# Two matmul stages of a small-head attention, cut for 32x64 and 64x32 parts of the array

### What does this kernel compute?

```
q, k, v = x @ Wq.T, x @ Wk.T, x @ Wv.T          # (32, 64, 512) -> 16 heads of 32
beta    = minimum(cond, 4.0)                      # one number for each sequence
scores  = (q * beta) @ k^T / sqrt(32)             # per sequence and head: 64 x 64
scores  = where(causal, scores, lowest)
attn    = softmax(scores)
out     = (attn @ v, heads joined) @ Wo.T
x = x + ffn(out)      # table-coded weights, silu(gate) * up, down
x = x + second layer  # adapters, selected rows, a second attention and a gated MLP
```

### What does the change do?

The keys are copied once, as they are, into kT. A score matmul takes one head: 32 rows (the features of the head), 64 queries and 64 keys, on parts of 32x64; the four heads of a feature block go to four PSUM banks. That makes 64 matmuls of 64 columns where there were 32 of 128 columns. The two sequences of a pair now lie side by side along the free dimension, and two heads share the 128 partitions. The transposed probabilities hold no zero blocks, so probT is copied whole, in two copies per pair instead of four, and is no longer cleared at the start. Attending takes one sequence and one head: 64 rows, 32 outputs, 64 columns, on parts of 64x32, again 64 matmuls instead of 32. Scale and mask become four VectorE passes of 128x512 instead of two of 128x1024, as beta now belongs to a sequence of the free dimension. The output parts are copied per sequence of a pair, after all attending of the chunk.

```diff
@@ scores
-                for e in range(KD):
+                for half in range(KD // 2):
                     for b in range(BC):
-                        j, t = b % 2, b // 2
-                        for r in range(2):
-                            rows = slice(64 * r, 64 * r + 64)
-                            at_col = (e % 2) * 256 + t * P
-                            mm = nc.tensor.matmul(PS[64 * j:64 * j + 64, 2 * r + e // 2, at_col:at_col + P],
-                                                  qT[rows, e, b * S:(b + 1) * S], kbd[rows, e, b, :], start=True,
-                                                  stop=True, skip_group_check=True)
+                        for a in range(2):
+                            for hh in range(4):
+                                rows = slice(HD0 * hh, HD0 * hh + HD0)
+                                tokens = slice(b * S, (b + 1) * S)
+                                at_col = (half * BC + b) * S
+                                mm = nc.tensor.matmul(PS[64 * a:64 * a + 64, hh, at_col:at_col + S],
+                                                      qT[rows, 2 * half + a, tokens], kT[rows, 2 * half + a, tokens],
+                                                      start=True, stop=True, skip_group_check=True)
@@ attend
-                    for h in range(NH0):
-                        e, r = h // 4, h // 2 % 2
-                        mm = nc.tensor.matmul(PS[32 * (h % 4):32 * (h % 4) + 32, o_bank(c) + t, e * P:(e + 1) * P],
-                                              v_sb[:, c % 2, t, h * HD0:(h + 1) * HD0], probT[:, t, 8 * r + 2 * e + h % 2, :],
-                                              start=True, stop=True, skip_group_check=True)
-                    mm.then_inc(pv_done, 1)
+                    for e in range(KD):
+                        for j in range(2):
+                            rows = slice(64 * j, 64 * j + 64)
+                            for hh in range(4):
+                                h = 4 * e + hh
+                                at_col = e * P + t * S
+                                mm = nc.tensor.matmul(PS[32 * hh:32 * hh + 32, o_bank(c) + j, at_col:at_col + S],
+                                                      v_sb[rows, c % 2, t, h * HD0:(h + 1) * HD0],
+                                                      probT[rows, t, 2 * hh + e // 2, (e % 2) * S:(e % 2 + 1) * S],
+                                                      start=True, stop=True, skip_group_check=True)
+                mm.then_inc(pv_done, 1)
@@ copy_keys
-                for j in range(2):
-                    ins = nc.scalar.activation(kbd[:, 2 * bank:2 * bank + 2, :, j * S:(j + 1) * S], src, ACT.Copy,
-                                               scale=head_sb[:, j:j + 1])
-                ins.then_inc(k_copied, 1)
+                nc.scalar.copy(kT[:, 2 * bank:2 * bank + 2, :].rearrange("p a b -> p (a b)"),
+                               PS[:, k_bank(c) + bank, :]).then_inc(k_copied, 1)
@@ copy_prob
-                    for h in range(2):
-                        for j in range(2):
-                            src = PS[64 * h:64 * h + 64, 2 * t:2 * t + 2, :].rearrange("p a (m j q) -> p (a m) j q", j=2, q=S)
-                            dst = probT[64 * j:64 * j + 64, t, :, j * S:(j + 1) * S].rearrange("p (m h) q -> p m h q", h=2)
-                            ins = nc.scalar.copy(dst[:, :, h, :], src[:, :, j, :])
+                    for n in range(2):
+                        ins = nc.scalar.copy(probT[:, t, 4 * n:4 * n + 4, :].rearrange("p a b -> p (a b)"),
+                                             PS[:, 2 * t + n, :])
                     ins.then_inc(pt_copied, 1)
@@ split_out (ScalarE; VectorE's low part has the same shapes)
-                for t in range(NP_):
-                    act.wait_ge(pv_done, 2 * c + t + 1)
-                    nc.scalar.copy(oT[0][:, :, t * P:(t + 1) * P],
-                                   PS[:, o_bank(c) + t, :].rearrange("p (e q) -> p e q", e=KD)).then_inc(ot_hi, 1)
+                act.wait_ge(pv_done, c + 1)
+                for j in range(2):
+                    whole, high, _ = out_part(c, j)
+                    nc.scalar.copy(high, whole).then_inc(ot_hi, 1)
@@ scale_and_mask (VectorE)
                 for t in range(NP_):
-                    out = prob[:, t, :, :].rearrange("p (g h) k -> p g (h k)", h=2)
-                    src = PS[:, 0:KD, :].rearrange("p a (e c) -> p (a e) c", e=2)[:, :, t * P:(t + 1) * P]
-                    m2 = mask[:, :].unsqueeze(1).to_broadcast([P, NH0 // 2, 2 * S])
-                    nc.vector.scalar_tensor_tensor(out, src, beta[:, 2 * i + t:2 * i + t + 1], m2,
-                                                   ALU.mult, ALU.add).then_inc(soft, 1)
+                    out = prob[:, t, :, :].rearrange("p (g j) k -> p g j k", j=2)
+                    for j in range(2):
+                        b = 2 * t + j
+                        ins = nc.vector.scalar_tensor_tensor(out[:, :, j, :], scores_of[:, :, b, :],
+                                                             beta[:, BC * i + b:BC * i + b + 1], m8, ALU.mult, ALU.add)
+                    ins.then_inc(soft, 1)
@@ first_keys_half (VectorE): one plain copy to kT in place of two scaled ones; both clears of probT are gone
```

More of the change, by code:

```diff
@@ L60, with adaln_ffn_kernel @@
 TABW = 3 * ROPE_W + 1
-def adaln_ffn_kernel(nc, xT, w0, idx, lut, cond, causal, head_of_pair, w1, aT, bmT, tokens_adapter, adapter_of_row, scalings,
+def adaln_ffn_kernel(nc, xT, w0, idx, lut, cond, causal, w1, aT, bmT, tokens_adapter, adapter_of_row, scalings,
                      router, slots, rope, causal2, pair_base, ln, wq, wk, wv, bias, wo, wgate, wup, wdown,
@@ L79, in adaln_ffn_kernel @@
         mask = at("mask", 512, [2 * S], F32)
-        beta = at("beta", 1536, [B // 2], F32)
+        beta = at("beta", 1024, [B], F32)
         lut_sb = at("lut_sb", 1600, [LUTN], F32)
@@ L111, in adaln_ffn_kernel @@
         yc = at("yc", o, [KD, CA], F32); o += 4096
-        kbd = at("kbd", o, [KD, BC, 2 * S], F32); o += 8192
+        kT = at("kT", o, [KD, CA], F32); o += 8192
         v_sb = at("v_sb", o, [2, NP_, D], F32); o += 8192
@@ L115, in adaln_ffn_kernel @@
         prob = at("prob", o, [NP_, NH0, S], F32); o += 8192
-        probT = at("probT", o, [NP_, NH0, P], F32); o += 16384
+        probT = at("probT", o, [NP_, NH0 // 2, P], F32); o += 16384
         oT = [at(f"oT{i}", o + 4096 * i, [KD, CA], F32R) for i in range(2)]; o += 8192
@@ L170, in adaln_ffn_kernel @@
         stat = little("stat", [8, NSB])
-        head_sb = little("head_sb", [2])
         assert small <= o
@@ L268, in adaln_ffn_kernel @@
         consts_in = sem("consts_in")
-        head_in = sem("head_in")
         lut_in = sem("lut_in")
         ident_made = sem("ident_made")
-        zeroed = sem("zeroed")
-        zeroed_low = sem("zeroed_low")
+        ones_made = sem("ones_made")
         beta_ready = sem("beta_ready")
@@ L504, in _ @@
             load_first_x(1)
-            sp.dma_start(head_sb[:, :], head_of_pair).then_inc(head_in, 16)
             for m in range(2, NPARTS - 1):
@@ L631, in _ @@
                                     base=0, pattern=[[-1, P]], channel_multiplier=1).then_inc(ident_made, 1)
-            nc.gpsimd.memset(probT[:, 1, :, :], 0.0).then_inc(zeroed, 1)
-            nc.gpsimd.memset(onesr[:, :], 1.0).then_inc(zeroed, 1)
+            nc.gpsimd.memset(onesr[:, :], 1.0).then_inc(ones_made, 1)
             for sb in range(NSB):
@@ L1179, in copy_keys @@
                 act.wait_ge(k_done, 2 * c + bank + 1)
-                src = PS[:, k_bank(c) + bank, :].rearrange("p (e b t) -> p e b t", e=2, b=BC)
-                for j in range(2):
-                    ins = nc.scalar.activation(kbd[:, 2 * bank:2 * bank + 2, :, j * S:(j + 1) * S], src, ACT.Copy,
-                                               scale=head_sb[:, j:j + 1])
-                ins.then_inc(k_copied, 1)
+                nc.scalar.copy(kT[:, 2 * bank:2 * bank + 2, :].rearrange("p a b -> p (a b)"),
+                               PS[:, k_bank(c) + bank, :]).then_inc(k_copied, 1)
             def copy_queries(c):
@@ L1209, in copy_prob, with out_part @@
             def copy_prob(c):
-                if c == 0:
-                    act.wait_ge(zeroed, 1)
-                    act.wait_ge(zeroed_low, 1)
                 for t in range(NP_):
                     act.wait_ge(pt_done, 2 * c + t + 1)
-                    for h in range(2):
-                        for j in range(2):
-                            src = PS[64 * h:64 * h + 64, 2 * t:2 * t + 2, :].rearrange("p a (m j q) -> p (a m) j q", j=2, q=S)
-                            dst = probT[64 * j:64 * j + 64, t, :, j * S:(j + 1) * S].rearrange("p (m h) q -> p m h q", h=2)
-                            ins = nc.scalar.copy(dst[:, :, h, :], src[:, :, j, :])
+                    for n in range(2):
```

(36 more changed lines are left out.)

### Where does the old version spend its time?

One profiled execution on the slowest core, in us unless ns is written; L12 is line 12 of the kernel. 1 busy time (PEld: TensorE's weight loads), 2 busy tenths in 40 slices (PEclk: granted clock), 3 DMA queues, 4 the chain that ended last, 5 costly groups with the idle time before them and its releaser, 6 DMA issues.

```text
span 889.5 us, 13641 instructions
## 1 busy us (share of the span) xinstructions
PE 852.6 (96%) x5384; PEld 715.1 (80%) x5384; DVE 669.3 (75%) x828; ACT 374.5 (42%) x826; POOL 8.5 (1%) x14
## 2 busy tenths in 40 slices
PE   7999999999999999989999999999999999996997
PEld 7899999998878788877888888888788445885996
DVE  5798897898898998788998884435454767866664
ACT  6776777768752312122121211221222013774553
POOL 1000000000000000000000000000000000000000
PEclk9999999999999999999999999999999999997999
DMA  7101201211533101010010101004636614530000
GB/s 276 42 25 66 67 25 43 67 43 48 184 128 144 35 0 36 1 35 18 18 36 9 47 0 60 1 0 175 238 119 228 257 71 180 246 111 32 1 0 24
DMA packets 26161, 69.78 MB, mean 78 GB/s; under 512 B 3200, under 2 KB 11776, under 8 KB 24064
## 3 DMA queue, kind: packets, MB, share of 16 engines
q1 hardware_dynamic: 25632, 67.53, 21.1%
q0 software_dynamic: 480, 1.57, 0.5%
HBM read 55.98 MB, written 13.11 MB: 78 GB/s over the span
## 4 chain that ended last, share of the span: by engine, by line
PE 76%; DVE 13%; ACT 6%; DMA 2%; issue 2%; POOL 0%; DVEq 0%; SPq 0%; ACTq 0%
PE PS L822 22%; PE PS L873 11%; PE PS L1114 5%; PE PS L1007 5%; PE PS L728 5%; PE PS L951 4%; PE PS L666 4%; ACT prob L1206 3%; PE PS L779 3%; PE PS L1126 2%; PE PS L1052 2%; PE PS L681 2%; PE PS L742 2%; PE PS L768 1%; DVE spare L1485 1%
## 5 line engine op out<-in xcount | busy, mean ns | idle before, releaser
L822 PE MATMUL PS<-ys,wtabA 128*128 (+1 forms) x576 | 135.4, 390 | 1.0 <-DVE hf L1701 1.0
L822 PEld LDWEIGHTS PS<-ys,wtabA 128*128 128x128 f32 x576 | 107.6, 188 | 24.4 <-issue 1.3
L1293 ACT ACTIVATE sg<-PS 128x512 f32<-128x512 f32 x42 | 25.1, 599 | 187.8 <-PE PS L822 187.8
L822 PE MATMUL PS<-ys,wtabB 128*128 (+1 forms) x384 | 89.7, 389 | 0.0
L822 PEld LDWEIGHTS PS<-ys,wtabB 128*128 128x128 f32 x384 | 72.1, 188 | 15.0
L666 PE MATMUL PS<-xs,w_sb 128*128 128x256 f32 x672 | 82.3, 284 | 0.3 <-DVE xs L1593 0.3
L666 PEld LDWEIGHTS PS<-xs,w_sb 128*128 128x128 f32 x672 | 80.9, 192 | 1.6 <-issue 1.6
L1206 ACT ACTIVATE prob<-prob,negmax 128x64 f32<-128x64 f32 x256 | 62.9, 337 | 8.7 <-DVE negmax L1629 8.7
L873 PE MATMUL PS<-hs,wtabA 128*128 128x512 f32 x272 | 66.5, 389 | 0.0
L1701 DVE TENSOR_TENSOR hf<-sg,PS 128x512 f32<-128x512 f32 x42 | 28.9, 688 | 43.9 <-PE PS L822 23.4
L873 PEld LDWEIGHTS PS<-hs,wtabA 128*128 128x128 f32 x272 | 51.1, 188 | 10.6
(11 more groups left out here) (222 smaller groups left out, 1449.1 us busy)
## 6 DMA issues: line engine op xcount, KB each, us to landing
idx_raw<-in_idx SPq DMA_DIRECT2D x22, 384.0 KB, 3.1
y_dram<-yc SPq DMA_DIRECT2D x8, 512.0 KB, 3.8
y_raw<-y_dram SPq DMA_DIRECT2D x4, 1024.0 KB, 8.3
h_dram<-h_tile SPq DMA_DIRECT2D x16, 256.0 KB, 2.0
out_rows<-out_tile SPq DMA_DIRECT2D x16, 256.0 KB, 2.0
wo_sb<-in_wo SPq DMA_DIRECT2D x1, 4096.0 KB, 13.3
wg_sb<-in_wgate SPq DMA_DIRECT2D x2, 2048.0 KB, 9.0
wu_sb<-in_wup SPq DMA_DIRECT2D x4, 1024.0 KB, 7.7
```

The lines of the kernel that those rows point to most:

```text
L822: mm = nc.tensor.matmul(PS[:, 4 + 2 * (f % 2) + q, :], w[a][:, q * D + k * P:q * D + (k + 1) * P], ys[b][:, k, bass.ds(c * CF, CF)], start ...
```

### How long did it take before?

| what | value |
|---|---|
| time, median of 3 runs | 890.12 us (889.6 to 890.48) |
| profiled execution, its own time / span | 891.64 us / 889.5 us |
| PE busy | 852.6 us (96%), 5384 instructions |
| PEld (weight loads) busy | 715.1 us (80%) |
| DVE busy | 669.3 us (75%) |
| ACT busy | 374.5 us (42%) |
| chain that ended last, by engine | PE 76%, DVE 13%, ACT 6% |
| chain, PE lines of the attention | L728 5%, L666 4%, L779 3%, L742 2%, L768 1% |
| one DVE pass over 128x512 with an operand in PSUM (L1701) | 688 ns |

### What was expected?

TensorE, almost without a break, was taken as the bound, with xs waits capping savings: six turns -6.5 us, the two at the end -2.5, scale and mask +1.6, sum -7.4, giving 883 us, range 877 to 898.

### What happened to the run time?

New time over old: 1.0103, so slower.

The kernel became slower: 899.98 us (899.77 to 902.35) against 890.3 us of the kernel before on the same chip, ratio 1.0103 with a 95% interval of 1.0089 to 1.0116. The forecast was 883 us, with a range that ended at 898.

What follows compares the result with a forecast made beforehand.

Steps and rivals of the forecast that it cites:

- the stream through a part, not the issue, sets it: In attending and scores, streaming paces the small matmuls: about 1.05 us a stage, saving 1.7 us per chunk over both.
- a bunch of eight: Eight matmuls of 64 columns on eight array parts in attending or scores, forecast to take 0.06 to 0.07 us.
- The other side: Sustained issue limits small matmuls in attending and scores: 3.2 us a stage, kernel about 911 us; chance of slower 0.25.
- The wait for the next xs: Next keys wait for xs, capping savings at about 0.9 us in turns with busy VectorE, at most 1.4 in others.
- Scale and mask in four passes: On VectorE, four passes of 512 instead of two cost 0.2 us more per chunk, 1.6 us in all.
- the sum: The forecast's total over the kernel: -6.5 - 2.5 + 1.6 = -7.4 us.
- The shorter copies of keys and probabilities: Claimed to save nothing, as ScalarE's probT copies ended before the values.

### Why was the prediction wrong?

**The main cause.** The change made TensorE's small matmuls quick enough to run out of instructions. Instructions come in 16 KB blocks of 256, and a block of these is used up in about 1.7 us, while at the stops of the first six turns the matmuls of the next one began 3.0 to 3.7 us after those of the block in hand had begun. In the changed kernel TensorE stood still once in each of seven scores stages, 0.36 to 1.91 us, 9.37 us in all. Attending and scores without the stops would have been 4.06 us shorter than before; with them they are 5.3 us longer, of the 9.7 us by which the medians differ (899.98 against 890.3 us). What shows it is a shift: in a kernel with the changed attending and the old scores, 128 small instructions put at the start, where TensorE waits anyway, and nothing else, took the stops in the scores from 5.1 to 0.4 us and the time from 897.96 to 889.45 us (ratio to the kernel before 1.0076 and 0.9966). In a kernel with the old attending and the changed scores the same shift brought 3.4 us of stops, behind 88, 93, 99, 104, 110 and 115 pairs of weight load and matmul of the scores in six turns, just where the block edges had been worked out to be. Its time, 889.75 us without and 892.69 us with the shift (0.9987 and 1.0004, with intervals that overlap), does not show a loss by itself; the stops and their places do.

The Trainium skill, page Runtime: NRT & Kernel Launch, section Instruction fetch mechanics, says that an engine's instructions arrive in 16 KiB blocks of 256 while the current block runs, and that crossing an edge is mostly hidden. The traces agree on the block (one 16 KB packet ahead of each stop, edges where a period of 256 puts them). They do not agree that it is hidden here: 1.35 to 1.91 us in six stages of the changed kernel.

**Step that failed: "the stream through a part, not the issue, sets it".** The prediction took 0.06 to 0.07 us for a bunch of eight, from four instructions starting within 20 ns, and so 1.05 us a stage. Such a start shows what can be under way at once, out of instructions already there; it says nothing of the supply. Where nothing stopped them, attending took 1.42 us (11.1 ns a pair) and the scores 1.52 us (11.9 ns a pair, measured with the old attending in front). So even the undisturbed saving was 0.47 and 0.39 us per stage instead of about 0.85 each; per chunk 0.58 us appeared in the changed kernel once the stops are taken out, not 1.7. What sets the 11 to 12 ns stays open: with 128 columns in each score matmul in place of 64 and as many matmuls, the stage took 0.58 us more beside the stops, which fits neither the stream nor the count of instructions alone.

**The other side.** The prediction named the right family of danger, a sustained limit on issue, with 911 us. It had the wrong form: not 0.03 us for every matmul instruction but 11 to 12 ns and a stop at a block edge. Its price did not follow from its own figure either: 3.2 us a stage is 0.025 us for each of 128 instructions; 0.03 us would be 3.8 us a stage and some 921 us.

**The wait for the next xs.** The prediction let it cap the saving at 0.9 to 1.4 us per turn. In the changed kernel the two stages together took 4.5 to 5.4 us, so TensorE came late enough and waited for xs in no turn (the one wait of 0.5 us is ahead of the first turn, where the kernel before had 0.3 us). The wait became large only where the stops were gone and less work stood between the values and the next keys: with half of the values moved between attending and the scores it was 6.1 us in seven, which ate most of what the vanished stops (9.8 to 1.4 us) gave, and the kernel took 896.15 us.

**What held in part.** Scale and mask in four passes cost 0.25 us per chunk on the chain where 0.2 was forecast. The 1.6 us that the sum charged for all eight chunks did not show: they cost time only in turns that wait for VectorE, about 0.5 us in two. The shorter copies of keys and probabilities gave nothing that shows: the values hide them, before as after.

**Not foreseen.** The clock fell to 1.2 GHz for 3.4 us behind the longest stop, which made one stage of keys 1.26 us longer, and once more behind a wait of 2.0 us, which cost 1.48 us in the last output projection. The attention also began about 0.9 us later, in the first projections; the cause was not tested.

### What carries over to other kernels?

Count instructions as well as cycles: where a block of 256 TensorE instructions would last less than some 2.6 us, expect a stop at its end, whatever the array could do. The blocks that ended in a stop held 1.7 to 2.6 us of work here, and in the attention of the kernel before, where the fastest 256 instructions in a row take 3.8 us, TensorE never stopped so; the range between was not tested, nor were other engines. Splitting matmuls over more parts doubles the instructions; here it lost for both of two neighbouring stages (ratio 1.0103), and for one of them it gained at best 0.3% (0.9966, in a test kernel whose result is not the reference's). When such a stage stops, look whether the stop sits behind the same instruction in other builds; a stage of few, slow instructions between two of many, or a shift of the program, tells supply from shape.

### What did the runs show of the hardware?

- A shift by 128 instructions of TensorE, far from the stage, changed a kernel's time by 8.5 us (897.96 to 889.45), and gave another 3.4 us of stops (889.75 to 892.69 us, a difference that is not clear of the noise). Two kernels that differ in one stage can thus differ by where the later blocks begin, and a small gain or loss of this kind of edit should be checked with a shift.
- At the stops of the changed kernel it took 3.0 to 3.7 us in turns 0 to 5 from the start of the first matmul of one block to TensorE's going on behind the next edge, and 2.0 us in the last chunk; with the old attending and the shift it took 2.5 to 2.9 us. In the changed kernel the 16 KB instruction packet started 2.2 to 2.7 us and ended 1.2 to 1.4 us before TensorE went on.
- More than four parts of the array work at once where no stop falls: the same columns took less time, 128 float32 instruction pairs of 64 columns in 1.42 us, against 64 pairs of 128 columns in 1.89 us on four parts.
- An idle time of 2.0 us was followed by a fall of the clock in the changed kernel, but 2.1 us at the same place was not in two others, where the projection behind it took 5.99 us (7.47 us in the changed kernel); in the kernel with the old scores and the shift 2.1 us was followed by a fall again (7.48 us). How long the gap is did not decide alone.
